# Rank of each edge among sorted keys: the table read once per group of four tiles instead of once per tile

## The diff under test

The table is copied once per group, and all four tiles look up in that copy. The four one-hot transposes go to one PSUM bank and are copied at once. The count of equal keys ahead covers the tiles ahead in the group as well: for tile j DVE compares (j + 1) * 128 keys, with a mask `prior` that is one everywhere and `upto` in the last block. The key transposes of the next group are put behind the first lookup of this one.

```diff
--- before.py
+++ after.py
@@ -483,12 +483,13 @@
             ph = ExitStack()
             with ph:
                 tab = [alloc(ph, f"table{k}", [P, NT]) for k in range(2)]
-                oT = [alloc(ph, f"ohloT{k}", [P, P]) for k in range(2)]
-                oh_psum = B[3][:, 0:P // 2].bitcast(f16)
-                kb = (2, 7)
-                ub = (4, 5)
-                eqj = alloc(ph, "eq", [P, P])
-                lkj = alloc(ph, "found", [P, NT])
+                oT = [alloc(ph, f"ohloT{k}", [P, G * P]) for k in range(2)]
+                OT = B[3][:, 0:G * P // 2].bitcast(f16)
+                KB = (B[2], B[7])
+                UB = (B[4], B[5])
+                prior = alloc(ph, "prior", [P, G * P])
+                eqj = [alloc(ph, f"eq{k}", [P, G * P]) for k in range(2)]
+                lkj = [alloc(ph, f"found{k}", [P, NT]) for k in range(2)]
                 cnt = [alloc(ph, f"earlier{s}", [P, G]) for s in range(2)]
                 rk = [alloc(ph, f"rank{s}", [P, G]) for s in range(2)]
                 ri = [alloc(ph, f"rank_int{s}", [P, G], i32) for s in range(2)]
@@ -539,15 +540,13 @@
                     @block.scalar
                     def _(act):
                         def body(g, s, i, last):
-                            for j in range(G):
-                                t, b = g * G + j, j % 2
-                                if isinstance(t, int) and t == 0:
-                                    act.wait_ge(r_init, 1)
-                                need(act, r_upd, t)
-                                need(act, r_look, t - 1)
-                                nc.scalar.copy(tab[b][:], B[0][:, 0:NT]).then_inc(r_tab, 1)
-                                act.wait_ge(r_ott, t + 1)
-                                nc.scalar.copy(oT[b][:], oh_psum).then_inc(r_ot, 1)
+                            if isinstance(g, int) and g == 0:
+                                act.wait_ge(r_init, 1)
+                            need(act, r_upd, g)
+                            need(act, r_look, G * (g - 1))
+                            nc.scalar.copy(tab[s][:], B[0][:, 0:NT]).then_inc(r_tab, 1)
+                            act.wait_ge(r_ott, g + 1)
+                            nc.scalar.copy(oT[s][:], OT).then_inc(r_ot, 1)
                             act.wait_ge(r_et, g + 1)
                             nc.scalar.copy(eT[s][:], B[6][:, 0:P]).then_inc(r_eta, 1)
                         groups(act, body)
@@ -556,32 +555,44 @@
                     def _(pe):
                         nc.tensor.matmul(B[0][:, 0:NT], ident[:], start[:], start=True, stop=True).then_inc(r_init, 1)
 
+                        def spread(g, s):
+                            pe.wait_ge(r_ix, g + 1)
+                            need(pe, r_eq, G * (g - 1))
+                            for j in range(G):
+                                t = nc.tensor.transpose(KB[s][:, j * P:(j + 1) * P], kcol[s][:, j:j + 1].to_broadcast([P, P]),
+                                                        ident[:])
+                            t.then_inc(r_tk, 1)
+
                         def body(g, s, i, last):
                             pe.wait_ge(r_oh, g + 1)
+                            need(pe, r_ot, g)
                             for j in range(G):
-                                t, b = g * G + j, j % 2
-                                need(pe, r_ot, t)
-                                nc.tensor.transpose(oh_psum, ohlo[0][s][:, j, :], identh[:]).then_inc(r_ott, 1)
-                                need(pe, r_eq, t - 1)
-                                nc.tensor.transpose(B[kb[b]][:, 0:P], kcol[s][:, j:j + 1].to_broadcast([P, P]), ident[:])\
-                                    .then_inc(r_tk, 1)
-                                pe.wait_ge(r_tab, t + 1)
-                                nc.tensor.matmul(B[0][:, 0:NT], ohlo[0][s][:, j, :], ohhi[0][s][:, j, :],
-                                                 start=False, stop=True, skip_group_check=True).then_inc(r_upd, 1)
-                                first = isinstance(t, int) and t == 0
+                                t = nc.tensor.transpose(OT[:, j * P:(j + 1) * P], ohlo[0][s][:, j, :], identh[:])
+                            t.then_inc(r_ott, 1)
+                            for j in range(G):
+                                first = isinstance(g, int) and g == 0 and j == 0
                                 nc.tensor.matmul(B[1][:, 0:NT], ohlo[1][s][:, j, :], ohhi[1][s][:, j, :],
                                                  start=first, stop=last and j == G - 1)
-                                pe.wait_ge(r_ot, t + 1)
-                                need(pe, r_rank, t - 1)
-                                nc.tensor.matmul(B[ub[b]][:, 0:NT], oT[b][:], tab[b][:], start=True, stop=True)\
-                                    .then_inc(r_look, 1)
+                            pe.wait_ge(r_tab, g + 1)
+                            for j in range(G):
+                                t = nc.tensor.matmul(B[0][:, 0:NT], ohlo[0][s][:, j, :], ohhi[0][s][:, j, :],
+                                                     start=False, stop=True, skip_group_check=True)
+                            t.then_inc(r_upd, 1)
                             pe.wait_ge(e_ld[s], 16 * (i + 1) + 16 * last)
                             need(pe, r_pay, g)
                             nc.tensor.transpose(B[6][:, 0:P], ein[s][:, :, :].rearrange("p t k -> p (t k)"), ident[:])\
                                 .then_inc(r_et, 1)
+                            pe.wait_ge(r_ot, g + 1)
+                            for j in range(G):
+                                need(pe, r_rank, G * g + j - 1)
+                                nc.tensor.matmul(UB[j % 2][:, 0:NT], oT[s][:, j * P:(j + 1) * P], tab[s][:], start=True, stop=True)\
+                                    .then_inc(r_look, 1)
+                                if j == 0 and not late(g, 1):
+                                    spread(g + 1, 1 - s)
                             pe.wait_ge(r_eta, g + 1)
                             nc.tensor.matmul(B[6][:, 256:256 + G * HEADS], eT[s][:], wedge[:],
                                              start=True, stop=True).then_inc(r_ae, 1)
+                        spread(0, 0)
                         groups(pe, body)
 
                     @block.vector
@@ -589,6 +600,8 @@
                         c = Count(dve, r_ch)
                         for s in range(2):
                             c.did(nc.vector.memset(pd[s][:], 0.0))
+                        c.did(nc.vector.memset(prior[:, 0:(G - 1) * P], 1.0))
+                        c.did(nc.vector.tensor_copy(prior[:, (G - 1) * P:G * P], upto[:]))
 
                         def keys(g, s):
 
@@ -596,6 +609,22 @@
                             need(dve, r_look, 4 * (g - 1))
                             c.did(nc.vector.tensor_copy(kcol[s][:], KF[0][:, t4]))
                             nc.vector.tensor_copy(ix[s][:], KI[:, 0, t4]).then_inc(r_ix, 1)
+
+                        def equal(g, s, j):
+
+                            w = (j + 1) * P
+                            nc.vector.scalar_tensor_tensor(eqj[j % 2][:, 0:w], KB[s][:, 0:w], kcol[s][:, j:j + 1],
+                                                           prior[:, G * P - w:G * P], ALU.is_equal, ALU.mult,
+                                                           accum_out=cnt[s][:, j:j + 1]).then_inc(r_eq, 1)
+
+                        def find(g, s, j):
+                            t = g * G + j
+                            dve.wait_ge(r_look, t + 1)
+                            dve.wait_ge(r_eq, t + 1)
+                            nc.vector.tensor_tensor_reduce(
+                                out=lkj[j % 2][:], in0=UB[j % 2][:, 0:NT], in1=ohhi[0][s][:, j, :], scale=1.0,
+                                scalar=cnt[s][:, j:j + 1], op0=ALU.mult, op1=ALU.add,
+                                accum_out=rk[s][:, j:j + 1]).then_inc(r_rank, 1)
 
                         keys(0, 0)
                         for j in range(G):
@@ -608,20 +637,14 @@
                             t4 = bass.ds(g * G, G)
                             if not late(g, 1):
                                 keys(g + 1, 1 - s)
+                            dve.wait_ge(r_tk, g + 1)
+                            equal(g, s, 0)
                             for j in range(G):
-                                t = g * G + j
-                                dve.wait_ge(r_tk, t + 1)
-                                nc.vector.scalar_tensor_tensor(eqj[:], B[kb[j % 2]][:, 0:P], kcol[s][:, j:j + 1],
-                                                               upto[:], ALU.is_equal, ALU.mult,
-                                                               accum_out=cnt[s][:, j:j + 1]).then_inc(r_eq, 1)
+                                if j < G - 1:
+                                    equal(g, s, j + 1)
                                 if not late(g, 1):
```

(11 more changed lines are left out.)

## The program it belongs to

```python
def gat(x, ea, ...):                      # layer 1, edges (src, dst)
    att = s_src[src] + s_dst[dst] + einsum(ea @ lin_edge_W.T, att_edge)
    att = where(att >= 0, att, 0.2 * att)
    exps = exp(att - segment_max(att, dst)[dst])
    alpha = exps / (segment_sum(exps, dst)[dst] + 1e-12)
    return segment_sum(x_proj[src] * alpha[:, :, None], dst) + bias
def mlp(x, e, ...):                       # layer 2, senders = src, receivers = dst
    h = tanh(tanh(concat([x[src], x[dst]]) @ W0 + b0) @ W1 + b1) @ W2 + b2
    return segment_mean(h * (e @ Wg), src)
x = layernorm(x + gat(x, ...)); x = layernorm(x + mlp(x, ...))
```

## The kernel as it stood

| | before |
|---|---|
| time, median of 3 (lowest, highest) | 5644.55 us (5631.92, 5662.18) |
| profiled execution, its own time | 5647.3 us |
| its span in the profile | 5645.7 us |
| busy in the span: PE, DVE, ACT, POOL | 4375.1, 3797.5, 2765.5, 3489.7 us |
| mean granted TensorE clock | 0.894 of full speed |
| rank stage, 1001 to 1101 us: busy PE, DVE, ACT, POOL | 75.65, 74.70, 31.63, 76.22 us |

### Profiler output for the unedited kernel

One profiled execution on the slowest core, in us unless ns is written; L12 is line 12 of the kernel. 1 busy time (PEld: TensorE's weight loads), 2 busy tenths in 40 slices (PEclk: granted clock), 3 DMA queues, 4 the chain that ended last, 5 costly groups with the idle time before them and its releaser, 6 DMA issues. The chain is left out here.

```text
span 5645.7 us, 98689 instructions
## 1 busy us (share of the span) xinstructions
PE 4375.1 (77%) x23300; PEld 3467.7 (61%) x23300; DVE 3797.5 (67%) x12481; ACT 2765.5 (49%) x6177; POOL 3489.7 (62%) x3119
## 2 busy tenths in 40 slices
PE   7999777777757764999999978888888888888300
PEld 5777333333334443999999967777777777777300
DVE  5666777777756665989898946555655665565464
ACT  1211333333323332666666656666666666666375
POOL 1111777777777774555555457777777777777332
PEclk9999888788878886999999989999999999999755
DMA  5666000000057664999999955555555555555397
GB/s 160 200 203 192 13 9 9 9 9 9 9 129 192 189 190 152 366 353 367 355 369 361 347 141 120 119 123 121 121 121 122 118 122 121 120 123 120 84 394 283
DMA packets 721257, 940.50 MB, mean 167 GB/s; under 512 B 179231, under 2 KB 632856, under 8 KB 708704
## 3 DMA queue, kind: packets, MB, share of 16 engines
q0 software_dynamic: 183840, 376.08, 29.6%
q10 hardware_dynamic: 216893, 321.19, 15.9%
q1 hardware_dynamic: 320471, 242.66, 13.4%
HBM read 514.78 MB, written 425.15 MB: 166 GB/s over the span
## 5 line engine op out<-in xcount | busy, mean ns | idle before, releaser
L1189 PE MATMUL bank<-w0r,n_x1T 128*128 128x406 f32 x4704 | 905.7, 352 | 36.7 <-ACT n_pa L1237 34.7
L1189 PEld LDWEIGHTS bank<-w0r,n_x1T 128*128 128x128 f32 x4704 | 870.7, 190 | 59.8 <-ACT n_pa L1237 57.7
L1330 POOL DMA_INDIRECT out_x<-u_sums,u_row x392 | 672.6, 1716 | 239.1 <-issue 169.7
L1383 PE MATMUL bank<-u_h,w1r 128*108 128x512 f32 (+1 forms) x2646 | 741.5, 428 | 0.0
L1383 PEld LDWEIGHTS bank<-u_h,w1r 128*108 128x108 f32 (+1 forms) x2646 | 471.3, 186 | 142.0
L1065 POOL DMA_INDIRECT n_cg<-CT,n_last x392 | 443.0, 1130 | 177.0 <-issue 95.1
L1313 POOL DMA_INDIRECT u_pa<-PA,u_rows x392 | 444.9, 1135 | 165.9 <-issue 107.0
L681 POOL DMA_INDIRECT xg<-XP,m_src x392 | 438.3, 1118 | 128.4 <-issue 99.1
L1313 POOL DMA_INDIRECT u_pb<-PB,u_rows x392 | 433.6, 1106 | 119.5 <-issue 119.5
L576 PE MATMUL bank<-table,ohloT 128*128 128x392 f32 x784 | 429.4, 636 | 82.4 <-DVE rank L621 82.0
L1383 PE MATMUL bank<-w2r,u_h 108*128 108x256 f32 x3528 | 480.8, 281 | 0.2 <-DVE u_h L1574 0.2
(11 more groups left out here) (258 smaller groups left out, 10108.4 us busy)
## 6 DMA issues: line engine op xcount, KB each, us to landing
PA<-n_pa ACTq DMA_DIRECT2D x98, 816.0 KB, 6.1
PB<-n_pb ACTq DMA_DIRECT2D x98, 812.0 KB
XP<-xps POOLq DMA_DIRECT2D x98, 528.0 KB, 4.1
CT<-ct ACTq DMA_DIRECT2D x98, 528.0 KB
n_xp<-XP SPq DMA_DIRECT2D x98, 528.0 KB, 8.5
xin<-in_x SPq DMA_DIRECT2D x97, 512.0 KB, 4.8
n_x<-in_x SPq DMA_DIRECT2D x97, 512.0 KB, 9.9
out_x<-n_x ACTq DMA_DIRECT2D x97, 512.0 KB, 5.0
```

The costliest lines, as they stand in the source:

```text
L1189: o = nc.tensor.matmul(acc, xT[s][p][:, k, e], w0r[q][:, 2 * half + k, :], start=(n == 0), stop=(n == len(terms) - 1))
L1330: pool.indirect_dma_start(out=out, out_offset=bass.IndirectOffsetOnAxis(ap=si[s][:, j:j + 1], axis=0), in_=yo[s][:, j, :], in_offset=None, ...
L1383: o = nc.tensor.matmul(acc, a[p], b[q], start=(start and n == 0), stop=(stop and n == 2))
```

## Measured

The kernel needs nearly the same time, 0.28% more.

| | before | after |
|---|---|---|
| time, median of 20 runs (lowest, highest) | 5642.80 us (5631.92, 5662.18) | 5662.51 us (5643.44, 5667.91) |
| ratio, 95% interval | | 1.0028 (1.0019 to 1.0038) |
| profiled execution, its own time / span | 5647.3 / 5645.7 us | 5657.2 / 5655.6 us |
| rank stage, first to last scatter issued | 586.5 to 1583.1: 996.6 us | 587.4 to 1579.3: 991.9 us |
| message stage, first to last gather | 1593.3 to 2149.8: 556.5 us | 1589.5 to 2143.1: 553.6 us |

The kernel became slower by 0.28%, a difference clear of noise and inside the half per cent that the prediction calls no change. The stage that was changed did not become longer in the profiled executions. The node stage (it combines the attention result, normalizes, and multiplies by W0) has the same lines of code in both kernels, and it took 22.8 us more.

The account below looks back on a forecast made before the run. GpSimd's gathers and scatters were taken to set the rank stage's pace, 10.3 us per group; 0 us from ACT and TensorE and 0 us from DVE left the kernel at 5645 us, range 5622 to 5670.

Parts of the forecast that it names:

- The pace of the changed stage: Rank stage: GpSimd's four gathers and four scatters per group set the pace, 10.3 us per group, 1.01 ms for 98 groups.
- Nothing gained from ACT and TensorE: Rank stage: fewer table copies, one-hot copies and rounds between TensorE and ACT bring 0 us, as GpSimd doesn't wait for them.
- DVE's added work: Rank stage: wider comparisons add 768 columns, 0.8 us per group, taken from DVE's 2.3 us wait for the gather; 0 us overall.
- The way to slower: Rank stage: a late first lookup holds DVE over 1.5 us, group 10.8 us, kernel 50 us slower, 5695 us; slower 0.11.
- the sum: Whole kernel: 0 us from ACT and TensorE plus 0 us from DVE, while a DVE group stays below 10.3 us.

Follow-up runs that it names:

- the short kernels: The kernel before and the changed one, each ended behind the rank stage with all later stages left out: 1588.70 us and 1590.14 us.

## Looking back

### Why the prediction was right, and what it left out

The forecast was no change: 5645 us, with 0.78 for within 0.5%, and a range of 5622 to 5670 us. The kernel took 5662.51 us, ratio 1.0028 (1.0019 to 1.0038).

**The pace of the changed stage: right.** The prediction said that GpSimd, with eight gathers and scatters per group of 0.98 us and 0.30 us of issue between them, bounds the rank stage (the one that was changed) at 10.3 us per group, and that nothing else does. Ended behind this stage, the kernel before took 1588.70 us and the changed one 1590.14 us, 1.4 us apart. With GpSimd's four gathers per group left out as well, the stage fell from 10.23 to 7.81 us per group in the kernel before. That is the main cause of the measured outcome: what the change does to TensorE, ACT and DVE disappears behind GpSimd.

**Nothing gained from ACT and TensorE: right.** ACT's busy time in the stage fell from 31.63 to 12.24 us per 100 us, and the stage kept its length. The chain of table copies wasn't even second in line: without the gathers the kernel before kept DVE busy 95% of the time.

**DVE's added work: right in size, and nearly in where it goes.** Forecast were 0.8 us per group, at 1.02 ns a column (a slope between two different instructions, which the comparisons bear out with 1.04 ns), all of it taken out of DVE's wait for the gather, 2.3 us down to about 1.5 us. The comparisons took 2.18 in place of 1.38 us per group. The wait fell by less, from 202.9 us to 151.4 us over some 90 groups, from 2.3 to 1.7 us per group, and DVE's whole work grew from 7.7 to 8.1 us per group (74.70 and 79.49 us of 100) and not by 0.8 us, since its one-hots got shorter.

**The way to slower: real, but hidden.** The prediction named the first lookup of a group, now behind four transposes, eight products and one copy, and held a loss there unlikely because DVE had about 4 us of other work in that time. In a group of the changed kernel without the gathers DVE had 3.1 us, and the first lookup was 0.88 us late; over 66 groups DVE waited 0.60 us per group for lookups. There the changed kernel needed 9.17 us per group against 7.81 us, 1488.15 us against 1354.95 us. Under GpSimd's 10.3 us both fit. So what GpSimd's pace hides is a loss of 133 us, and not a gain. TensorE's granted clock was lower in the changed one, 0.87 against 0.95, and its part in the 133 us wasn't separated.

**What the sum had no term for: the 20 us.** In the traces the node stage, whose code is the same, is the one that got longer: 1046.3 us after, 1023.5 us before. The three other large stages together got 13.4 us shorter, so this pair of executions is 9.9 us apart and the medians 19.7 us; where the other half of those lies, the two traces can't say. The step that failed was unspoken, that a stage which isn't touched keeps its time. The runs show that it depends on how many instructions precede it. With idle instructions that put the later code of ACT, TensorE and DVE back to its old place the changed kernel ran at 0.9994 (0.9982 to 1.0007) of the kernel before, and its node stage took 1026.5 us. With two idle instructions added on DVE and nothing else, the kernel before took 1.0042 (1.0028 to 1.0055) and its node stage 1040.3 us. Moving back ACT's code alone (1038.6 us) or TensorE's alone (1043.0 us) was not enough; both of these kernels still had DVE's two instructions.

That the time lies in the forecast range of 5622 to 5670 us is thus in part luck: nothing in the forecast foresaw these 20 us, and the kernel before with the two idle instructions took 5672.07 us, outside the range.

It isn't the time at which the stage begins. It began at 2203.3 and 2207.7 us in the two kernels where it was fast, and at 2204.7 and 2205.9 us, in between, in two where it was slow.

What the traces show inside the stage is a TensorE that is nearly full and loses some of its time (busy 866.4 and 864.2 of 900 us in the two traces where the stage was fast, 846.8 to 854.9 us in the five where it was slow), and a DVE that waits longer for the gather of the CT rows (45.0 and 47.7 us in the two fast stages, 55.5 to 66.7 us in the five slow ones, 2250 to 3220 us). All of this is one trace per kernel. The DMA engines are busy 90% or more in nearly every slice of the stage; that a late gather has little room for that reason is an inference. DMA share and queues in the node stage of the changed kernel, 2300 to 3200 us (the share in 40 slices, in tenths; then packets, MB, share of 16 engines):

```profile
DMA  9999999998999999999999999999999999998999
...
q10 hardware_dynamic: 132788, 183.69, 58.6%
q1 hardware_dynamic: 87758, 88.52, 29.3%
q0 software_dynamic: 16052, 45.20, 16.2%
```

How the place of the code gets to the gather stays open. The obvious way would be instruction fetches. The Trainium skill (Runtime: NRT & Kernel Launch, section "Instruction fetch mechanics") says that code comes in blocks of 256 instructions, and that a taken branch to a block outside the current window of two forces a DMA fetch before execution goes on. No such fetch is seen in the loops here: in this stretch the two instruction queues, q8 and q14 of the profile's page, have no packet at all in either kernel. They have some as the stage begins, up to 2285 us before and 2277 us after; whether these set the rhythm of the loops wasn't tried. The experiments show that the length of the code ahead matters, not by which mechanism. That the idle instructions work through their place in the code and not through the short time they take is argued from the changed kernel with all three engines moved back, which was fast with about a hundred of them; a run that adds a whole block of 256, and so keeps the place inside a block, wasn't made. Whether ACT's or TensorE's shift alone would also be enough in the kernel before, and whether taking back DVE's two alone would mend the changed kernel, wasn't tried either.

### What to carry to other kernels

Before work is moved off an engine, find the engine that never waits: here GpSimd's idle time was nearly all issue (211.8 of 218.2 us), 0.30 us at a time, and no change elsewhere could move the stage. An engine's slack (DVE's 2.3 us in front of the gather) also hides costs, so a change that measures as nothing may be a loss as soon as the bound is lifted; a short kernel with the bound taken out tells. And when a small difference remains, compare the lengths of the stages that were not touched, and repeat the old kernel with a few idle instructions before a cause is sought in the edit.

### What the runs showed of the hardware that I had not expected

- A loop that is not edited changed its time by 1.2 to 2.6% with the number of instructions ahead of it (one trace per arrangement): the node stage took 1023.5 and 1026.5 us with ACT's, TensorE's and DVE's code in the old place, and 1038.6, 1040.3, 1043.0, 1046.3 and 1050.2 us in five other arrangements. Two idle semaphore increments on DVE were enough for 1040.3 us, and for a ratio of 1.0042 (1.0028 to 1.0055) over five runs.
- The same holds in smaller size, and the other way round, elsewhere. The edge MLP stage (first to last gather of PA) took 1955.9, 1955.0 and 1957.5 us in the three kernels with TensorE's code moved, and 1959.9 to 1961.7 us in the four with it in the old place. The message stage falls into the same two sets, 553.6 to 553.9 us and 556.2 to 558.7 us. So some 9 us of the node stage's 23 us came back. One trace each; I didn't test it by itself.
- GpSimd's indirect DMA of 128 rows kept its price in the rank stage of the full and the short kernels, with ACT busy 12 or 32% of the time: 0.97 us for the gather of 16 bytes per row, 0.98 to 0.99 us for the scatter of 32 bytes, and 0.30 us between two. It is no constant of the chip: in the node stage, with 361 GB/s on the DMA engines, the gathers of 128 rows from CT took 1.13 us in the mean and up to 1.98 us.
